# Linear attention: the first half's running sums ahead of the output projection on TensorE, statistics and products ahead of its bias on VectorE

**Profile.** One profiled execution on the slowest core, in us unless ns is written; L12 is line 12 of the kernel. 1 busy time (PEld: TensorE's weight loads), 2 busy tenths in 40 slices (PEclk: granted clock), 3 DMA queues, 4 the chain that ended last, 5 costly groups with the idle time before them and its releaser, 6 DMA issues. The chain is left out here.

```text
span 1671.5 us, 36037 instructions
## 1 busy us (share of the span) xinstructions
PE 1448.9 (87%) x13060; PEld 883.3 (53%) x13060; DVE 1121.1 (67%) x2654; ACT 702.0 (42%) x949; POOL 414.5 (25%) x717
## 2 busy tenths in 40 slices
PE   6895999999999788499999989999967864697797
PEld 4553666666666444134434334434327762696697
DVE  5996555555556698687868768778637755464467
ACT  2211233333223255436656556566644423425214
POOL 1332000000000254413222222322323441608302
PEclk9997999999999899679999999999989986898799
DMA  5000000000000154411201211120012226221203
GB/s 169 1 1 1 0 1 0 0 0 0 0 0 0 47 169 150 98 31 26 35 22 21 37 26 21 22 39 2 3 57 95 95 66 163 56 55 41 52 4 54
DMA packets 91543, 69.35 MB, mean 41 GB/s; under 512 B 49781, under 2 KB 72054, under 8 KB 91126
## 3 DMA queue, kind: packets, MB, share of 16 engines
q1 hardware_dynamic: 90662, 66.94, 16.1%
q10 hardware_dynamic: 720, 0.26, 0.1%
HBM read 43.66 MB, written 23.13 MB: 40 GB/s over the span
## 5 line engine op out<-in xcount | busy, mean ns | idle before, releaser
L1267 DVE TENSOR_REDUCE MP<-PS 128x1 f32<-128x512 f32 (+3 forms) x768 | 382.9, 551 | 103.5 <-PE PS L1408 64.4
L1384 ACT ACTIVATE PT<-PS 128x1024 f32<-128x1024 f32 (+3 forms) x384 | 290.1, 811 | 161.2 <-PE PS L1454 160.5
L1404 PE MATMUL PS<-KS,QS 96*128 96x512 bf16 (+3 forms) x768 | 240.1, 346 | 28.4 <-DMA KS<-qk_parts 21.3
L1454 PE MATMUL PS<-QS,KS 99*128 99x512 bf16 (+3 forms) x768 | 189.7, 331 | 14.6 <-issue 7.8
L1352 POOL TENSOR_SCALAR_AFFINE_SELECT PT<-PT 128x256 f32<-128x256 f32 x256 | 102.0, 407 | 369.0 <-ACT PT L1384 367.3
L716 ACT ACTIVATE SG<-PS 128x1024 f32<-128x1024 f32 x72 | 73.7, 1023 | 259.6 <-PE PS L759 259.5
L1404 PEld LDWEIGHTS PS<-KS,QS 96*128 96x128 bf16 x768 | 71.1, 98 | 203.6 <-DVE MP L1267 112.4
L664 DVE TENSOR_TENSOR HH<-PS,SG 128x1024 f32<-128x1024 f32 x72 | 88.1, 1224 | 132.8 <-PE PS L765 132.7
L1431 PE MATMUL PS<-PT,VG 128*32 128x512 f32 (+3 forms) x1536 | 163.7, 498 | 5.9 <-POOL PT L1352 5.5
L748 PEld LDWEIGHTS PS<-WD,HH 128*128 128x128 f32 x1152 | 138.7, 192 | 30.6 <-issue 30.6
L748 PE MATMUL PS<-WD,HH 128*128 128x128 f32 x1152 | 138.9, 275 | 0.0
(11 more groups left out here) (308 smaller groups left out, 2403.6 us busy)
## 6 DMA issues: line engine op xcount, KB each, us to landing
future_v<-VF SPq DMA_DIRECT2D x8, 1024.0 KB, 4.3
VF<-future_v SPq DMA_DIRECT2D x8, 1024.0 KB, 6.4
qk_parts<-PARTS SPq DMA_DIRECT2D x24, 256.0 KB, 2.6
QS<-qk_parts SPq DMA_DIRECT2D x96, 64.0 KB
KS<-qk_parts SPq DMA_DIRECT2D x96, 64.0 KB
XR<-ht_mid SPq DMA_DIRECT2D x8, 512.0 KB, 18.4
h<-H SPq DMA_DIRECT2D x8, 256.0 KB, 2.3
H<-h SPq DMA_DIRECT2D x8, 256.0 KB, 2.9
```

Source lines behind the costliest of these rows:

```text
L1267: nc.vector.reduce_max(c.MP[:, t, half, h:h + 1], c.PS[:, max_bank(u), 0:w], X_AXIS).then_inc(max_taken, 1)
L1384: nc.scalar.activation(c.PT[:, u % 2, p, :, 0:w], c.PS[:, 2 * p:2 * p + 2, 0:w], ACT.Exp).then_inc(exp_done, 1)
L1404: last = nc.tensor.matmul(c.PS[:, bank, 0:w], c.QS[0:KM, slot, h, t * P:(t + 1) * P], c.KS[0:KM, slot, h, 512 * half:512 * half + w], star ...
L1454: mm = nc.tensor.matmul(c.PS[:, h, 0:w], c.KS[0:KA, g, h, s * P:(s + 1) * P], c.QS[0:KA, g, h, first:first + w], start=True, stop=True)
```

**Timings so far.**

| | before |
|---|---|
| median of 3 runs | 1679.05 us (1679.04 to 1679.32) |
| the profiled execution's own time | 1673.22 us |
| span of its profile | 1671.5 us |
| TensorE matmul busy | 1448.9 us (87%) |
| VectorE busy | 1121.1 us (67%) |
| ScalarE busy | 702.0 us (42%) |
| GpSimd busy | 414.5 us (25%) |
| mean granted TensorE clock | 0.932 |

**Task.**

```python
h = _layernorm(x, axis=-1) * (1 + ca) + sa
Q = (h @ wq + bq);  K = (h @ wk + bk);  V = (h @ wv + bv)      # per head
Q, K = elu(Q) + 1.0, elu(K) + 1.0
kv = jnp.cumsum(jnp.einsum('bhtf,bhtg->bhtfg', K, V), axis=2)
Z = 1.0 / (jnp.einsum('bhtf,bhtf->bht', Q, jnp.cumsum(K, axis=2)) + 1e-06)
out = jnp.einsum('bhtf,bhtfg->bhtg', Q, kv) * Z[..., None]
x = x + ga * (out @ wo + bo)
```

**Change tried.** On VectorE `products(i + 1, 0)` is issued in round i, behind the features and the statistics and ahead of `projected(i, 0)`; before, it stood at the head of round i+1, behind both `projected` calls. `stats(i + 2)` moves from between the two `projected` calls to ahead of both. On TensorE the running sums of a half become a function, `sums`, and those of the first half of chunk i+1 are issued ahead of the output projection of chunk i. GpSimd and ScalarE keep their orders.

```diff
             for h in range(2):
                 features(0, h)
+            products(0, 0)
             for i in range(NC):
                 more = i + 1 < NC
-                products(i, 0)
                 if more:
                     apply(i + 1)
                 products(i, 1)
...
                     features(i + 1, 0)
                     features(i + 1, 1)
-                projected(i, 0)
                 if i + 2 < NC:
                     stats(i + 2)
+                if more:
+                    products(i + 1, 0)
+                projected(i, 0)
                 projected(i, 1)
...
+            def sums(i, h):
+                half, batches = HALF_BATCHES[h][1:]
+                pe.wait_ge(s["phi"], nth(i, h))
+                pe.wait_ge(s["k_sum"], 2 * i + h if i else 1)
+                pe.wait_ge(s["kv_dve"], nth(i, h))
+                kp = c.PS[:, h, 0:128]
+                nc.tensor.matmul(kp, c.UPTO[:, :], c.PHI[:, half, 64:128], start=True, stop=False)
+                nc.tensor.matmul(kp, c.ONES[:, :], c.KSUM[:, half, :], start=False, stop=True)
+                for b in batches:
+                    last = nc.tensor.matmul(c.PS[:, 4 + b, :], c.UPTO[:, :], c.KVP[:, i % 2, b, :],
+                                            start=(i == 0), stop=True, skip_group_check=True)
+                last.then_inc(s["cum_mm"], 1)
+
             turn(0)
             qkv(0)
+            sums(0, 0)
             for i in range(NC):
                 more = i + 1 < NC
-                for h, half, batches in HALF_BATCHES:
...
-                    last.then_inc(s["cum_mm"], 1)
+                sums(i, 1)
                 if more:
                     turn(i + 1)
                     qkv(i + 1)
...
                     turn_half(nc, c, 2 + h, 256, c.O, batches).then_inc(s["o_turned"], 1)
+                if more:
+                    sums(i + 1, 0)
                 for h, half, batches in HALF_BATCHES:
                     pe.wait_ge(s["o_out"], nth(i, h))
```

**Outcome.** Change in run time: +1.1%.

| | before | after |
|---|---|---|
| median | 1679.18 us, 4 runs (1679.04 to 1679.58) | 1698.1 us, 4 runs (1695.08 to 1700.56) |
| ratio, 95% interval | | 1.0111 (1.0095 to 1.0127) |
| profiled execution, its own time | 1673.22 us | 1699.14 us |
| span of the profile | 1671.5 us | 1697.4 us |
| first XN of linear attention to first XN of the stage behind it | 20.0 to 158.4: 138.4 us | 21.1 to 179.5: 158.4 us |

The change costs 18.9 us in the medians. In the traces linear attention alone grew by 158.4 - 138.4 = 20.0 us; the code of everything behind it is the same. The two spans lie 25.9 us apart, more than the medians: the profiled execution of before was 6 us faster than its median, and 4.8 us of the difference lie behind linear attention.

A forecast was written before the change was run, and what follows sets the result against it. VectorE was taken to bound linear attention, with TensorE nearly full. Six longer rounds, +10.4 us, less about 1.4 us gave +9 us: 1688 us, range 1684 to 1692, slower by over 0.2% at 0.88.

The forecast's parts named there:

- the earlier sums: TensorE, first half's running sums: start after O's four transposes, at 103.9 instead of 105.20; alone some 0.5 us a round back.
- the new wait: VectorE before XN: Y starts 1.40 us after PROD's start, XN cannot pass GpSimd's RSTD; stall of about 2.3 us.
- the round by this chain alone: Linear attention round, XN to next XN through PROD, Y and RSTD: 17.2 us instead of 15.47, growth 1.7 us.
- PROD 12.75 us behind XN: VectorE: PROD follows the start of the sums by 2.37 us, so could start at about 106.25, 12.75 us after XN.
- six rounds: +10.4 us: Linear attention: XN of chunks 2 to 7 depends on a late RSTD, so six rounds grow, +10.4 us.
- about 1.4 us off for the stage's end and for less contention: Taken off in all: last chunk has no RSTD to wait for, VectorE operations may meet less GpSimd work.

**Why the prediction missed the time.**

The kernel was forecast at 1688 us (1684 to 1692) and took 1698.1 us against 1679.18: slower, as forecast, but by 18.9 us, not 9.

**The main cause.** On GpSimd the reciprocal standard deviation (RSTD) of a later chunk stands behind the gate and residual of the bias result Y. The change put Y behind the products on VectorE, so RSTD comes later and the normalisation XN waits 2.25 us for it in each of six rounds. With nothing but RSTD moved ahead of the gate on GpSimd, and the change otherwise whole, the kernel took 1677.9 us beside 1677.8 us before: the loss was gone. In linear attention the stall itself is about half of the loss, 9.4 of 20.0 us. The other half is TensorE's clock, which fell in five rounds and in the stage's end because TensorE now stands idle behind the stalled XN.

**Right: the earlier sums.** The first half's running sums were to start about 0.5 us behind the first transpose of the attention's output O; it was 0.44 us (98.94 to 99.38).

**Right: the new wait.** Y was to start 1.40 us after the products with Q (PROD), and XN 3.05 us after Y, with a stall near 2.3 us. The trace has 1.40, 2.99 and 2.25 us.

**Right only at the full clock: the round by this chain alone.** A round of 17.2 us was worked out where the kernel before takes 15.47 us. With TensorE's idle time filled by six unread float32 matmuls a round, the stall stayed, the clock stayed at 1.00 and the rounds behind the first took 17.04 to 17.16 us. Six rounds were to bring 10.4 us; with that filling they brought 9.9 us (101.83 against 91.93 us).

**Wrong: PROD 12.75 us behind XN, and so "six rounds: +10.4 us".** The round was added up as 12.75 + 1.40 + 3.05 us. The last two terms held. The first one priced TensorE's work between XN and the sums at the durations of the kernel before, all of them taken at a clock of 1.00; the prediction said that TensorE was nearly full, left out what idling would do to it, and named no rival with the clock in it. In the five rounds in which the clock fell PROD came 13.8 to 15.1 us behind XN; with the idle time filled it came at 12.67 to 12.78 us. The stall leaves TensorE idle for 2.04 and then 1.2 to 1.45 us in each round, where the kernel before has 0.81 and 0.23 us; the granted clock then falls for some microseconds (0.81 to 0.91 over a round), the projection that takes 0.59 us takes 1.06 us, and features, sums and products come later. The rounds took 18.2 to 19.5 us. Linear attention grew by 20.0 us in the traces; with the idle time filled it grew by 9.4 us, so 10.6 us are the clock's.

The whole kernel shows this less clearly. Filled with bf16 zeros it stood 8.0 us above before (5.4 to 11.7), against 18.9 us unfilled. With three float32 matmuls a round it stood 13.6 us above, and with six 18.7 us, in spite of fast rounds; with six the stages behind linear attention ran 8.3 us longer than in the changed kernel. Why is not settled.

The Trainium skill, in "TensorE: Matmul & The Clock Gate", section "HAM oscillation — how this bites in real kernels", describes such a cycle: a wait between bursts of matmuls, there for a DMA, takes the clock down, and the next burst starts slow, each time anew. This case agrees, with a wait for VectorE's XN: 0.81 to 0.91 with the wait, 1.00 with the idle time filled.

**Wrong, and small: about 1.4 us off for the stage's end and for less contention.** In the changed kernel the end, from the last XN to the next stage's first, grew by 1.8 us with the lower clock (33.97 to 35.76). With the idle time filled it shrank by 0.5 us (33.44), and the six rounds came 0.5 us under the 10.4, so about 1.0 us of the 1.4 is seen at the full clock.

**What to carry to other kernels.**

Before moving an operation back on one engine, follow its result on the others until their queues come back: here a bias that nobody seemed to need soon stood, two GpSimd instructions away, ahead of the statistics of another chunk. When such a wait is added to a loop in which TensorE is nearly full, price the round twice, once at the full clock and once with its next burst slow, for the clock can cost as much as the wait: here 10.6 us beside 9.4. If the order is wanted all the same, move the neighbour engine's small operation ahead of the one that became late. Here that took the loss away, and the kernel with the new order was then as fast as before and no faster (ratio 0.9996, 0.9973 to 1.0018).

**What the runs showed of the hardware.**

- Some tenths of a microsecond of idle time went with the clock. With 2.04 and 1.21 to 1.45 us of idle time ahead of the two transposes the clock fell in every round behind the first; with about 1.1 and 1.45 us, in the kernel with the bias ahead of the products again, in four rounds of five; with 1.15 to 1.29 and 1.0 us, in two kernels, in one round of ten. So the idle time alone doesn't decide every single round. The same wait on VectorE, 2.25 us, cost 1.6 us a round with the clock at 1.00 and 2.8 to 4.0 us with the lower one.
- bf16 matmuls of zeros in the idle time held the clock in five of six rounds, float32 ones with data in all six.
- Four XN took 2.98 us where the gate and residual of both halves ran beside them on GpSimd, 2.14 us where those of one half did, and 1.11 us in the changed kernel's second chunk, where none did. The Trainium skill, in "SBUF — State Buffer", section "SBUF: two separate sides", tells of a pair of ports that VectorE and GpSimd share and that one instruction holds alone; the rows agree in direction, and no run here took the ports apart.
- One program's executions differed by some 9 us (1673.93 to 1683.2 us of the kernel before beside three of the kernels), as much as half of what the change costs.
